# Softmax attention with its middle head groups written out, and the division of the context moved

### Which function is being tuned?

```python
def _L0_attn_b_ref(x, Wq, bq, Wk, bk, Wv, bv, Wo, bo, gamma, beta):
    ...
    scores = jnp.einsum('bhqd,bhkd->bhqk', q, k) * scale
    attn = jax.nn.softmax(scores, axis=-1)
    context = jnp.einsum('bhqk,bhkd->bhqd', attn, v)
    context = context.transpose(0, 2, 1, 3).reshape(B, S, D)
    output = context @ Wo + bo
    y = x + output
    ...
x = x + _L0_attn_a_ref(_layernorm(x, axis=-1), ...)
x = x + _L0_ffn_ref(_layernorm(x, axis=-1), ...)
x = x + _L0_attn_b_ref(_layernorm(x, axis=-1), ...)
x = x + _L0_ffn_ref(_layernorm(x, axis=-1), ...)
```

### What does the change do?

The loop over the two middle head groups becomes a loop of the program that writes the kernel, so their steps stand in the code once each, with constant wait counts, for all engines that walk the list (GpSimd and the DMA queue keep their loops). VectorE's two operations per turn become one copy of the transposed context with its denominator column, from PSUM into a new buffer `ctxraw`. The division is a step of its own, "norm": behind the turn of unit 2 of the last group it divides units 0 to 2 for all heads (one reciprocal of 192 columns, three multiplications of 512 columns), and behind the last turn it divides unit 3 (a reciprocal of 64 columns, one multiplication).

```diff
--- before.py
+++ after.py
@@ -1053,7 +1053,9 @@
                 shift_parts = sb("shift_parts", [P, QT, HG, PARTS], BF16)
                 shift_rows = sb("shift_rows", [HG * PARTS, 2, QH], BF16)
                 ctxT = sb("ctxT", [P, QH])
-                rden = sb("b_rden", [P, 2, QT, HG])
+                rden = sb("b_rden", [P, NT, HEADS])
+
+                ctxraw = sb("ctxraw", [P, NT, HEADS, DK + 1])
                 shift_in = [sem(f"shift_in{s}") for s in range(UNITS)]
                 v_staged = [sem(f"v_staged{b}") for b in range(BATCH)]
                 act_filled, act_drained, dve_filled, dve_drained, values_done = (
@@ -1097,6 +1099,8 @@
                                     yield "values", s - 1, KT - 1, j // 2
                                 if kt == 2 and j == 1 and (s or not first):
                                     yield "turn", s - 1, 0, 0
+                                    if last and s == UNITS - 1:
+                                        yield "norm", 0, 0, UNITS - 1
                             if kt == 5 and not (last and s == UNITS - 1):
                                 yield "rows", s + 1, 0, 0
 
@@ -1108,7 +1112,8 @@
                 opening += [("shift", 0, 0, 0), ("rows", 0, 0, 0)]
                 opening += max_tiles(1, 1, MAX_TILES // 2)
                 closing = [("values", UNITS - 1, KT - 1, half) for half in range(2)]
-                closing += [("context", UNITS - 1, 0, 0), ("turn", UNITS - 1, 0, 0)]
+                closing += [("context", UNITS - 1, 0, 0), ("turn", UNITS - 1, 0, 0),
+                            ("norm", 0, UNITS - 1, UNITS)]
 
                 def numbered(work, to_act, to_dve):
 
@@ -1121,9 +1126,9 @@
                             to_act += 1
                             if kind == "score":
                                 scored[s, a] = to_act
-                        elif kind in ("max", "turn"):
+                        elif kind in ("max", "turn", "norm"):
                             out.append((kind, s, a, j, to_dve))
-                            to_dve += kind == "turn" or j == 0
+                            to_dve += kind == "turn" or kind == "max" and j == 0
                         else:
                             out.append((kind, s, a, j, scored.get((s, a), start)))
                     return out, to_act, to_dve
@@ -1140,7 +1145,7 @@
                 def in_group(work, i, repeat=1):
 
                     for kind, s, a, j, place in work:
-                        size, ring = ((GROUP_DVE, DVE_RING) if kind in ("max", "turn") else (GROUP_ACT, ACT_RING))
+                        size, ring = ((GROUP_DVE, DVE_RING) if kind in ("max", "turn", "norm") else (GROUP_ACT, ACT_RING))
                         slot = place % ring
                         if ring == ACT_RING:
                             bank = banks[slot]
@@ -1155,7 +1160,7 @@
                         step(*w)
                     for w in in_group(first_group, 0):
                         step(*w)
-                    with eng.Fori(1, HGROUPS - 1) as i:
+                    for i in range(1, HGROUPS - 1):
                         for w in in_group(middle_group, i, i):
                             step(*w)
                     for w in in_group(last_group, HGROUPS - 1):
@@ -1274,13 +1279,19 @@
 
                                 dve.wait_ge(dve_filled, place + 1)
                                 turned = bank[:, 0, :].rearrange("p (q h d) -> p q h d", q=QT, h=HG)
-                                dve.reciprocal(rden[:, s % 2], turned[:, :, :, DK]).then_inc(rden_ready, 1)
-                                dve.wait_ge(rden_ready, u + 1)
-                                dve.tensor_tensor(ctxb[:, QT * s:QT * (s + 1), bass.ds(i * HG * DK, HG * DK)]
-                                                  .rearrange("p q (h d) -> p q h d", h=HG),
-                                                  turned[:, :, :, 0:DK],
-                                                  rden[:, s % 2].unsqueeze(3).broadcast_to([P, QT, HG, DK]), ALU.mult
-                                                  ).then_inc(dve_drained, 1)
+                                dve.tensor_copy(ctxraw[:, QT * s:QT * (s + 1), bass.ds(i * HG, HG), :],
+                                                turned[:, :, :, 0:DK + 1]).then_inc(dve_drained, 1)
+                            elif kind == "norm":
+
+                                dve.wait_ge(dve_drained, place)
+                                lo, hi = QT * a, QT * j
+                                dve.reciprocal(rden[:, lo:hi], ctxraw[:, lo:hi, :, DK]).then_inc(rden_ready, 1)
+                                dve.wait_ge(rden_ready, 1 + a // (UNITS - 1))
+                                for t in range(lo, hi, QT):
+                                    dve.tensor_tensor(ctxb[:, t:t + QT, :].rearrange("p q (h d) -> p (q h) d", d=DK),
+                                                      ctxraw[:, t:t + QT, :, 0:DK].rearrange("p q h d -> p (q h) d"),
+                                                      rden[:, t:t + QT, :].rearrange("p q h -> p (q h)").unsqueeze(2)
+                                                      .broadcast_to([P, QT * HEADS, DK]), ALU.mult)
 
                         rounds(dve, step)
 
```

### What did one profiled run look like?

One profiled execution on the slowest core, in us unless ns is written; L12 is line 12 of the kernel. 1 busy time (PEld: TensorE's weight loads), 2 busy tenths in 40 slices (PEclk: granted clock), 3 DMA queues, 4 the chain that ended last, 5 costly groups with the idle time before them and its releaser, 6 DMA issues. The chain is left out here.

```text
span 653.4 us, 14421 instructions
## 1 busy us (share of the span) xinstructions
PE 548.8 (84%) x4919; PEld 294.3 (45%) x4920; DVE 472.1 (72%) x872; ACT 425.7 (65%) x764; POOL 125.3 (19%) x184
## 2 busy tenths in 40 slices
PE   3994899946445999999999899999999988499991
PEld 2883699943200222223333223232222255279991
DVE  6786344448778999999999789999996037734443
ACT  2225555513501899999999779999999955565550
POOL 1000466720010000000000000000002303057651
PEclk9995799986855799999999989999999998599996
DMA  6902111220661001001010010100000000211114
GB/s 172 349 3 66 26 48 44 47 87 1 214 221 49 2 15 35 14 6 38 14 39 14 5 38 13 39 14 10 31 3 1 2 2 0 66 37 49 45 44 140
DMA packets 32605, 33.35 MB, mean 51 GB/s; under 512 B 4006, under 2 KB 27366, under 8 KB 32550
## 3 DMA queue, kind: packets, MB, share of 16 engines
q1 hardware_dynamic: 29606, 26.57, 13.2%
q0 software_dynamic: 2944, 6.04, 3.6%
HBM read 19.89 MB, written 12.45 MB: 50 GB/s over the span
## 5 line engine op out<-in xcount | busy, mean ns | idle before, releaser
L1265 DVE TENSOR_REDUCE halves<-psum 128x2 f32<-128x1024 f32 x256 | 296.1, 1218 | 18.3 <-PE psum L1334 16.4
L1296 ACT ACTIVATE probs<-psum 128x512 f32<-128x512 f32 x512 | 275.3, 595 | 34.3 <-PE psum L1321 25.4
L1366 PE MATMUL psum<-probs,vst 128*32 128x256 f32 x2048 | 166.0, 397 | 7.4 <-ACT ctxT L1306 6.0
L1334 PE MATMUL psum<-kst,qst 48*128 48x512 bf16 x512 | 108.9, 407 | 22.2 <-DVE halves L1265 11.3
L1321 PE MATMUL psum<-qst,kst 51*128 51x512 bf16 x512 | 109.2, 394 | 3.3 <-issue 2.9
L792 PE MATMUL psum<-f_xT,f_w_now 128*128 128x128 f32 x736 | 91.4, 278 | 1.7 <-DVE f_xT L706 0.9
L1366 PEld LDWEIGHTS psum<-probs,vst 128*32 128x32 f32 x2048 | 41.1, 109 | 106.2 <-issue 51.0
L792 PEld LDWEIGHTS psum<-f_xT,f_w_now 128*128 128x128 f32 x736 | 87.0, 194 | 2.7 <-DVE f_xT L692 1.4
L1321 PEld LDWEIGHTS psum<-qst,kst 51*128 51x128 bf16 x512 | 28.9, 93 | 106.2 <-ACT probs L1296 93.1
L734 ACT ACTIVATE f_w_now<-w_sb 128x1024 f32 x46 | 48.4, 1057 | 29.9 <-PE psum L792 15.8
L817 POOL DMA_INDIRECT f_xin<-h_rows,f_source x46 | 44.5, 968 | 113.8 <-DVE f_dest L676 86.0
(11 more groups left out here) (190 smaller groups left out, 466.7 us busy)
## 6 DMA issues: line engine op xcount, KB each, us to landing
w_sb<-L_ffn_w SPq DMA_DIRECT2D x1, 4096.0 KB, 14.3
qst<-q_parts SPq DMA_DIRECT2D x64, 48.0 KB
kst<-k_parts SPq DMA_DIRECT2D x32, 96.0 KB
h_rows<-H SPq DMA_DIRECT2D x8, 256.0 KB, 2.3
work<-ys SPq DMA_DIRECT2D x8, 256.0 KB, 3.7
q_parts<-parts SPq DMA_DIRECT2D x4, 384.0 KB, 3.0
k_parts<-parts SPq DMA_DIRECT2D x4, 384.0 KB, 3.3
X<-L_attn_a_x SPq DMA_DIRECT2D x2, 512.0 KB, 4.5
```

The source lines that it names most:

```text
L1265: dve.tensor_reduce(halves[:, s % 2, half, qt, 2 * pair:2 * pair + 2], bank, AX_X, ALU.max, negate=True).then_inc(dve_drained, 1)
L1296: act.activation(probs[:, a % 4, j, :], bank, ACT.Exp, scale=SCALE).then_inc(act_drained, 1)
L1334: last = pe.matmul(bank[:, j, :], qst[at:at + PROWS, s, pair, qt * P:(qt + 1) * P], kst[at:at + PROWS, b, pair, half * 512:(half + 1) * 51 ...
L1366: last = pe.matmul(VALUE_BANK[32 * h:32 * (h + 1), cols], vst[:, b, a, h, :], probs[:, a % 4, h, cols], start=(a + j == 0), stop=(a + j == ...
```

### How long did it take before?

| what | before |
|---|---|
| time, median of 3 runs (lowest to highest) | 656.6 us (656.0 to 659.35) |
| the profiled execution: its time, its span | 655.19 us, 653.4 us |
| busy over the span: PE, DVE, ACT | 548.8 us (84%), 472.1 us (72%), 425.7 us (65%) |
| DVE row maxima, L1265 | 256 of 1218 ns |
| reciprocal L1277 and division L1279 | 16 each; the reciprocals 4.0 us busy in all |
| last unit, behind which the output stage starts: reciprocal, division | 0.26 us at 530.67, 0.29 us at 530.97 |
| a DVE multiplication of 128x512 elsewhere, L699 | 685 ns |
| granted clock in 277.5 to 355.6 us, and in 371 to 381 us | 1.00, and 0.66 |
| PE wait for ScalarE's exponentials at L1321, 240 to 500 us | 77.6 us in 194 waits |

### Did it help?

The kernel needs nearly the same time, 0.47% less.

The changed kernel takes 654.72 us (median of 20 runs, 652.37 to 658.01); the kernel before, timed beside it, takes 657.63 us (20 runs, 655.34 to 661.08). The ratio is 0.9953, with a 95% interval of 0.9933 to 0.9973: about 3 us faster, where 8.3 us were forecast.

The account below looks back on a forecast made before the run. The prediction took VectorE to bound the softmax attention, with TensorE and ScalarE running close behind. Its terms summed as 656.6 - 5.4 - 1.6 - 2.0 + 0.7 = 648.3 us, range 645.0 to 652.5 us.

Parts of the forecast that it names:

- The loop's jump and its slower units: Attention loop: without the jump back 5.4 us go; seven other units lose 0.23 us each, 1.6 us together.
- The way to the other side that the prediction feared: Each of two written-out groups stalls once for code not yet at TensorE: two 5.4 us stalls, about 659 us.
- The shorter work of VectorE per turn: Attention turns: one copy saves 0.28 us in each of 14 units, 3.9 us at most; about half expected, 2.0 us.
- VectorE sets the pace: Softmax attention: 16 row maxima per unit almost fill VectorE; its work between them delays banks TensorE and ScalarE share.
- The last division in front of the output stage: Behind the last turn: one more copy, a longer reciprocal and 512 columns where 128 were add about 0.7 us.

### Why was the prediction wrong?

The forecast was 648.3 us, from 656.6 us; measured were 654.72 us, beside 657.63 us, so 2.9 us were gained where the sum had 8.3 us. The main cause is the moved division. With the loop written out alone and the division left in every unit, the kernel took 648.77 us (0.9872 of before), and with the division moved as well it took 0.9953 of before: the move gained nothing inside the units and costs about 5.3 us (2.6 us either way) of the loop's gain of about 8.4 us (0.0128 of 656.25 us).

- **The loop's jump and its slower units (7.0 us forecast): right.** A unit is 512 query rows of four heads, and once in each comes the turn, TensorE's transposition of the finished context. The unit with the jump went from 24.98 us to 19.33 us, the others from 19.4-19.6 us to 19.32 us, and the first to the fourteenth turn from 258.48 us to 251.17 us, 7.3 us less. A second trace of the loop, in the kernel before with a few products that nobody reads (filler products) put on TensorE behind the attention, had the same 24.97 us at the jump. The way to the other side that the prediction feared, a stall for code that is not yet at TensorE in each of the two written-out groups, did not come: every unit between the first and the fourteenth turn takes 19.3 us.
- **The shorter work of VectorE per turn (2.0 us forecast): wrong, it was nothing.** The step that failed is "VectorE sets the pace". With the division left in each unit and only the loop written out, the same fourteen turns took 251.18 us, against 251.17 us with the copy. The 0.27 us that the copy saves became a wait of 0.28 us for TensorE. That VectorE was busy for 62.37 of the 64 us from 236 to 300 us looked like a bound; TensorE, busy for 62.81 of them, says more: in its queue the turn stands ahead of the next pair of score tiles, and that pair comes 0.85 us behind the turn's start with or without the division.
- **The last division in front of the output stage (0.7 us forecast): right in kind, far too small.** By itself it costs 1.07 us: copy, reciprocal of 64 columns and 512-column product take 1.62 us, where the two small operations took 0.59 us. While it runs TensorE idles, 1.96 us by its own row where it was 0.95, and the granted clock (1.00 is full, 0.50 half) falls: 0.77 and then 0.50 from 525 to 528 us, and eight products take 2.07 us, not 1.16. With eight filler products in that wait they take 1.16 us again, and the way from the last turn to the output stage's normalization is 1.04 us shorter. So the term was 2.1 us.
- **What the sum left out: TensorE's clock further behind.** Behind the output stage comes the router, small TensorE products that the experts wait for. It ran at 0.50 in the changed kernel's trace, and from the reciprocal of the second normalization, which goes on beside it, to the experts' first instruction it took 6.26 us, with VectorE idle for 5.17 us of them. In the kernel before, where the clock came back to 1.00 one group into the router, it took 1.89 us, and with filler products ahead of and in the router of the changed kernel 1.88 us. So half clock there costs 4.4 us in an execution that meets it. With these filler products the changed kernel gained 5.6 us by the ratios (649.36 us), and the loop alone 2.6 us (647.41 us); the two are then 2.4 us apart, which is the 2.1 us of the point above within the error.

The other 3 us or so of the 5.3 us stay open. They may have gone through the router's clock, but this is inferred from times whose errors overlap. The loop alone, too, was traced once with a router at half clock, so the division does not decide it alone, and how often either kernel meets it was not traced. Part may be chance ahead of the attention: its first turn came between 237.02 and 240.38 us in eight traces, with the same code up to there.

The clock's side fits what the Trainium skill says ("TensorE: Matmul & The Clock Gate", Part 1, What's actually happening): the default state is throttled, and activity releases the throttle, with 1.2 GHz and 2.4 GHz as the two states. The traces here agree in that it was 0.50 behind idle stretches and 1.00 where the wait was filled; but in the changed kernel's router TensorE's rows fill all the time from 546 to 555 us, and the clock stays at 0.50. On the jump the Trainium skill ("Advanced Engine Details and Errata", Control Flow Timing) names about 108 ns for a compare-and-branch; the traces have TensorE's weights idle for 3.21 and 3.15 us there, so for this loop the measurement decides. Why it stands that long, no run here shows.

### What carries over to other kernels?

Before an operation is cut from an engine that looks full, look at what the next instruction on that engine waits for once the cut is made: if the producer's own queue has something ahead of it for just as long, the cut buys a wait. Work that is collected and put at the end of a stage stands on the path there, and its price is not only its length: TensorE idles behind it and may run the next stage at half clock. This loop, whose body is a whole head group, paid for its jump with a standstill and a slow clock behind it, and writing it out was worth 8 us. A few products that nobody reads, put where TensorE waits, took up to 6 us off the changed kernel; the shortest by its ratio was the loop written out, the division left where it was, and such products around the router (0.9832 of before).

### What was not expected of the hardware?

- A jump back made its unit 5.4 us longer: TensorE's weights stood idle for 3.2 us, and the clock then fell, with a mean of 0.66 over the 10 us behind it, though TensorE's products had come without a gap before it.
- VectorE's reciprocal grows steeply with its columns: 0.25 us for 16, 0.55 us for 64 and 1.35 us for 192, or 6.25 ns a column from 64 to 192 ((1.35 - 0.55) / 128), where a product of 512 columns takes 0.69 us.
- Ten more filler products ahead of the router and six more in its first gap turned its clock from 0.50 into 1.00 over its whole length and took 5.6 us off the changed kernel.
